# Position sums written to DRAM from ScalarE's DMA queue instead of SyncE's

### What does this kernel compute?

```python
h = _L0_tok_ref(x, mask, word_emb, pos_emb, type_emb, gamma, beta)      # B, S, D = 128, 128, 256
h = h + _L0_attn_ref(_layernorm(h), Wq, Wk, Wv, Eq, Ek, Ev)
h = h + _L0_ffn_ref(_layernorm(h), W_r, W_k, W_v, mu_r, mu_k)

# inside _L0_attn_ref, 16 heads of 16
rel = clip(r[:, None] - r[None, :], -64, 64) + 64
a_q, a_k, a_v = Eq[rel], Ek[rel], Ev[rel]
content = einsum('bhld,bhmd->bhlm', q, k)
rel_k = einsum('bhld,lmd->bhlm', q, a_k)
rel_q = einsum('bhmd,lmd->bhlm', k, a_q)
attn = softmax((content + rel_k + rel_q + einsum('lmd,lmd->lm', a_q, a_k)) * scale)
out = einsum('bhlm,bhmd->bhld', attn, v) + einsum('bhlm,lmd->bhld', attn, a_v)
```

### What was edited?

The step `weigh_rel_out` is taken out of SyncE's program. ScalarE, which had a step of that name for the copy, issues the write itself right after the copy of each piece, with the same waits: for the group before's reads of `o_dram` ahead of piece 0, and for the end of its own copy. The reads stay with SyncE.

```diff
@@ block.sync
-            def weigh_rel_out(g, c):
-
-                if c == 0 and past(g):
-                    sp.wait_ge(orel_in, 64 * g)
-                    apart(sp)
-                bank, n = place("weigh_rel", g, c)
-                sp.wait_ge(empty[bank], n + 1)
-                apart(sp)
-                sp.dma_start(o_dram[c].rearrange("d j n -> j d n"), oav[:, 512 * c:512 * (c + 1)]).then_inc(oav_out[c], 16)
-
@@ run(dict(...)) of block.sync
-                     orel_load=orel_load, weigh_rel_out=weigh_rel_out, store=store))
+                     orel_load=orel_load, store=store))
@@ block.scalar, weigh_rel_out
                 act.wait_ge(full[bank], n + 1)
                 copy(oav[:, 512 * c:512 * (c + 1)], ps[bank][:, :]).then_inc(empty[bank], 1)
+                if c == 0 and past(g):
+                    act.wait_ge(orel_in, 64 * g)
+                    apart(act)
+                act.wait_ge(empty[bank], n + 1)
+                apart(act)
+                act.dma_start(o_dram[c].rearrange("d j n -> j d n"), oav[:, 512 * c:512 * (c + 1)]).then_inc(oav_out[c], 16)
```

### Where does the old version spend its time?

The page is one execution under the profiler, slowest core; times in us unless marked ns, Lnnn a source line. Parts: engine busy times, 40 slices in busy tenths (PEclk is TensorE's granted clock), DMA queues, the critical chain, the costliest instruction groups (busy, mean ns, idle before and its releaser), DMA issues.

```text
span 341.4 us, 9660 instructions; the slowest of 8 cores (334.6 to 341.4 us)
## 1 busy us (share of the span) xinstructions
PE 280.1 (82%) x3810; PEld 234.6 (69%) x3810; DVE 225.8 (66%) x880; ACT 166.4 (49%) x306; POOL 127.2 (37%) x132
## 2 busy tenths in 40 slices
PE   0585633899995899799999897999999999976395
PEld 0362433877984696588988775798889799865384
DVE  6946745576761477998839559887027987632863
ACT  5025333534563494246666661666648355833252
POOL 5124110048772604586368017454000687200200
PEclk9997856599998999899999999999999999999589
DMA  5642798005498240335942320379324000023002
GB/s 147 189 136 73 173 200 171 2 2 175 122 189 134 55 121 20 108 87 131 223 73 73 121 61 2 101 195 193 71 77 149 29 2 3 3 88 98 2 23 100
DMA packets 25290, 33.47 MB, mean 98 GB/s; under 512 B 10811, under 2 KB 20667, under 8 KB 23582
## 3 DMA queue, kind: packets, MB, share of 16 engines
q1 hardware_dynamic: 24478, 30.77, 36.5%
q0 software_dynamic: 768, 2.10, 2.5%
HBM read 20.28 MB, written 12.58 MB: 96 GB/s over the span
## 4 chain that ended last, share of the span: by engine, by line
PE 51%; DMA 22%; DVE 9%; issue 8%; SPq 3%; ACT 3%; POOL 2%; DVEq 0%; POOLq 0%; ACTq 0%
PE ps L951 17%; DMA o_dram<-split 9%; PE ps L972 7%; PE ps L1064 7%; PE ps L965 7%; PE ps L1089 4%; PE ps L1113 3%; DMA idty<-in_ids 3%; PE ps L1050 3%; DMA q_dram<-split 3%; DVE rq L834 2%; DMA qs<-q_dram 2%; PE ps L1037 2%; DMA orel<-o_dram 2%; SPq L410 2%
## 5 line engine op out<-in xcount | busy, mean ns | idle before, releaser
L539 POOL TENSOR_TENSOR rq<-rq,mx 128x512 f32<-128x512 f32 x64 | 66.2, 1049 | 58.1 <-DVE mx L834 57.9
L1064 PE MATMUL ps<-ks,qs 96*128 96x128 bf16 x256 | 62.3, 281 | 5.2 <-DVE mx L834 4.4
L951 PE MATMUL ps<-ident,rk 128*128 128x128 f32 x256 | 62.9, 293 | 0.0
L834 DVE CUSTOM_DVE_ANT_0 rq<-ps,rq 128x128 f32<-128x128 f32 x256 | 57.6, 283 | 6.7 <-PE ps L951 6.6
L634 ACT ACTIVATE rk<-ps 128x512 f32<-128x512 f32 x64 | 40.7, 648 | 33.1 <-PE ps L951 33.0
L556 ACT ACTIVATE split<-ps 128x512 bf16<-128x512 f32 (+1 forms) x48 | 28.0, 593 | 39.5 <-DVE ps L803 17.3
L951 PEld LDWEIGHTS ps<-ident,rk 128*128 128x128 f32 x256 | 36.8, 144 | 5.6 <-issue 2.9
L511 POOL TENSOR_TENSOR rstd<-veps,neghalf 128x2 f32<-128x2 f32 x24 | 18.2, 759 | 58.5 <-DVE veps L772 58.5
L951 PE MATMUL ps<-ident,rq 128*128 128x128 f32 x256 | 38.4, 274 | 0.2 <-ACT rk L634 0.2
L1064 PEld LDWEIGHTS ps<-ks,qs 96*128 96x128 bf16 x256 | 29.9, 117 | 12.3 <-DVE mx L834 6.8
L556 ACT ACTIVATE rq<-ps 128x512 f32<-128x512 f32 x47 | 25.2, 602 | 26.5 <-PE ps L1037 26.5
(11 more groups left out here) (99 smaller groups left out, 509.0 us busy)
## 6 DMA issues: line engine op xcount, KB each, us to landing
o_dram<-split SPq DMA_DIRECT2D x16, 256.0 KB
k_dram<-split SPq DMA_DIRECT2D x8, 384.0 KB, 4.1
ks<-k_dram SPq DMA_DIRECT2D x8, 384.0 KB, 4.8
q_dram<-split SPq DMA_DIRECT2D x8, 384.0 KB, 2.8
qs<-q_dram SPq DMA_DIRECT2D x8, 384.0 KB, 6.4
ks<-k_dram SPq DMA_DIRECT2D x8, 256.0 KB, 6.5
qs<-q_dram SPq DMA_DIRECT2D x8, 256.0 KB, 8.2
orel<-o_dram SPq DMA_DIRECT2D x16, 128.0 KB, 4.4
```

What stands on the lines that cost most here:

```text
L539: gps.tensor_tensor(part_, part_, mx[:, GB * u:GB * (u + 1)].unsqueeze(2).broadcast_to([P, GB, S]), ALU.subtract).then_inc(centred, 1)
L834: ins = vec.tensor_tensor_reduce(out=rq3[:, n, :], in0=ps[bank][:, b * S:(b + 1) * S], in1=rq3[:, n, :], scale=1.0, scalar=LOWEST, op0=ALU ...
L951: return mm(dst, src, ident[:, :], is_transpose=True, **kw)
L1064: mm(dst, qs4[0:KR, u, :, b], ks4[g % 2][0:KR, u, :, b], start=True, stop=False)
```

### How fast was the old version?

| | |
|---|---|
| time, median of 3 runs | 344.28 us (343.08 to 347.75) |
| profiled execution, span of the slowest core (core 6) | 341.4 us |
| spans of the 8 cores | 334.6 to 341.4 us |
| mean granted TensorE clock of the cores | 0.932 to 0.952 |
| TensorE busy | 280.1 us (82%) |
| VectorE busy | 225.8 us (66%) |
| ScalarE busy | 166.4 us (49%) |
| GpSimd busy | 127.2 us (37%) |
| chain that ended last: TensorE | 51% |
| chain that ended last: DMA | 22% |
| of it the writes `o_dram<-split` | 9% |
| bytes through SyncE's DMA queue | 30.77 MB of 33.47 MB |

### Faster or slower?

The kernel now needs 0.72% more time.

The changed kernel takes 347.28 us (median of 20 runs, 345.03 to 350.46), the kernel before beside it 344.71 us (median of 20 runs). The ratio is 1.0072, 95% interval 1.0051 to 1.0093: about 2.5 us slower, where 0.5 us slower was forecast.

A forecast was written before the change was run, and what follows sets the result against it. The prediction took the DRAM round trip of the position sums as the bound where the change acts: 344.3 us, less 0.5 for the earlier fourth write, plus 1 for ScalarE's issues, gives 344.8 us, range 341.5 to 348.0.

The forecast's parts named there:

- the earlier fourth write: Last group: fourth write issued some 2.2 us sooner waits in line, lands at 312.0 instead of 312.5 us; gain 0.5 us.
- ScalarE's time: 16 added issues, 10 us, mostly in idle time; delayed score drains in first three groups, 0.3 us each, 1 us in all.
- this risk: Last group: reads on a queue of their own mix with the writes and may take back some of the 0.5 us.
- Its way to a faster kernel: Other DMA engines, or writes not waiting for reads: fourth write lands 2.2 us earlier, a little won in earlier groups; 341.5 us.
- each write uses few engines: Between the last group's reads, about 4 to 5 of 16 engines carry the writes; DMA share 0.28, 106 GB/s.
- The round trip was worked out for the last group alone: Position sums' DRAM round trip sets the time; last group's reads start at 304.46, 306.94, 309.51 and about 312.5 us.

### Why was the prediction right in direction and too small in size?

The time, 347.28 us, lies in the range of 341.5 to 348.0 us, and the direction was right: a loss that the earlier fourth write doesn't pay for. But 0.5 us was forecast and 2.5 us came. The forecast loss was all ScalarE's time, and most of the measured one has another cause, so the direction was in part luck.

The main cause of the outcome: the writes of the position sums used to stand in SyncE's queue, in line with that queue's stores and reads; from ScalarE's queue they leave as soon as they are copied and run beside them, and the round trip that VectorE and TensorE wait for gets longer. From the copy of the first piece to the landing of the last read it grew from 18.80 to 20.60 us in group 1 and from 18.64 to 19.25 us in group 0 (means of 8 cores), and TensorE was 1.8 and 1.1 us later over these stages. With only group 1's four writes in ScalarE's queue that group's trip took 20.43 us and the kernel 1.0063 times the time before; with ScalarE held up for as long but no DMA moved the trip took 18.83 us and the kernel 1.0008 times (0.9973 to 1.0043).

What the 1.8 us of group 1 consist of is shown in part. With all reads held back until the fourth write has landed, that write landed 17.39 us after the first copy instead of 18.31 (16.51 before). With the two stores that stand ahead of the writes moved to another place, the trip took 19.66 us instead of 20.60. Each gives back 0.9 us. But with the stores moved and all writes still in SyncE's queue the trip was 0.9 us longer too, 19.72 us. So it isn't the second queue as such that costs in group 1. The old line, in which the stores held the first write back until two had gathered, was the fastest order measured, and the change gives it up. Why the writes move more slowly when they leave one by one is open. In group 0, without stores, the last write landed at 16.32 us before, 16.90 after and 16.33 with the reads held back, so the loss of its trip is what reads beside the writes take. TensorE lost more there (1.1 us) than the trip did (0.6); the rest isn't explained.

- **The earlier fourth write of the last group: right that it brings little, 0.5 us too much.** The prediction took the writes to go one behind another at 2.5 us each, whoever issues them, so that a write issued 2.2 us sooner lands 0.5 us sooner. It was issued at once (306.47, its copy at 305.76) and nothing came: the last group's trip takes 17.60 us, before 17.58. The reads, now served beside the writes, took the 0.5 us back: with the reads held back, the fourth write landed 14.72 us after the first copy instead of 15.27. The prediction named this risk without a price. Its way to a faster kernel had the writes served next to the reads without waiting for them; they were served so, and the reads cost the last write 0.6 us. That each write uses few engines was right: in group 1 of the kernel before, the first write's landing is told in four parts (189.95, 190.72, 191.13 and 191.20 us). The Trainium skill, page "DMA: Bandwidth & Descriptors", section "Why a DMA increments its semaphore by 16 and not by 1", says that a copy is split over the largest number of engines, up to 16, that divides its slowest dimension on both sides, and for copies issued from SyncE or ScalarE over the lowest-numbered ones; the slowest dimension of this write is 4, and the four landings agree.
- **ScalarE's time, 1 us for the 16 issues: right, if anything too much.** The issues take 0.53 us each. A kernel with ScalarE held up for that long and no DMA moved was slower by 0.08% (-0.27% to 0.43%), and its trace shows 0.7 us of TensorE's time.
- **The step that failed is the term that was missing: what the second queue takes from the transfers beside it.** The sum had it only as something that "may take some back" of the 0.5 us in the last group. It was largest in group 1, for whose round trip the sum had no term. There, SyncE stores group 0's result (512 packets of 1024 bytes) just ahead of the writes. Before, those packets went by in 2.7 us (183.68 to 186.43) and the writes followed. After, they run beside the writes and take 6.8 us (185.18 to 191.97), and the second write, issued at 187.27, lands at 197.0, 9.7 us later instead of 8.0 (185.74 to 193.76). With those stores moved elsewhere, ScalarE's queue cost nothing in group 1: 19.66 us against 19.72 us with SyncE's, both longer than the 18.80 us of the kernel before. The Trainium skill has the rule in the same page, section "Queues, rings and completion order": each engine takes turns between the queues that have work for it. By that rule the packets of each queue wait for those of the other. The trace agrees for the stores, which took 6.8 us instead of 2.7. For the second write, which lands 5.73 us after the first where it was 2.49 us before, turns with the stores are not all: it landed 5 us after their last packet had started (191.97 to 197.0).
- **The round trip was worked out for the last group alone, though it also bounds groups 0 and 1.** There the profile of before already showed VectorE waiting for the last read: in group 1 the normalization (VectorE, `h`) began at 201.69 us, after 4.04 us of idle time and 0.1 us after the read had landed, and it stands ahead of the next group's maxima. A trip 1.80 us longer came out as 1.76 us of TensorE's. For these groups the prediction counted only ScalarE's issues.

Two effects on TensorE that look larger and are not what lasts: the block of instructions that came late (stall 2.2 to 3.2 us instead of 0.5 to 1.7) and the lower clock behind it (1.2 GHz for some microseconds). They cost 2.7 us at once, but the wait for the round trip gave 0.9 us of it back, and with the stall back at 0.5 to 1.4 us by moving the stores the kernel still took 1.0075 times the time before, as the new place of the stores costs 0.9 us of trip by itself. How much of the 1.8 us would be left if the stall alone were removed and nothing else moved, no run shows.

Open is also whether ScalarE's time has a share in group 0's loss. Its trip took 18.64, 18.59 and 18.41 us in three kernels with SyncE's writes and 19.25, 19.20 and 19.54 us in three with ScalarE's; with ScalarE only held up it was 19.04 us, between the two.

### What carries over to other kernels?

Moving a DMA to another engine's queue takes it out of a line; here its packets and those of the first queue then slowed each other. So look for what it will run beside, and for who waits for the last transfer of the round trip, in every stage and not only at the end. An order in one queue can be worth more than an earlier issue: here stores, writes and reads in one line were faster than two lines, though one write waited 2.4 us for its turn to be issued. When a run moves something out of the way, make the same move in the kernel before as well: without it the stores would have been taken for harmless. And when a stall is found beside a slowdown, lay the lateness of the same instruction over the whole program: what is given back at the next wait was not the cost.

### What did the runs show of the hardware?

- Instruction blocks compete with data. Before the stall in group 1, the 16,384-byte block started 5.1 to 6.3 us after the one before it in the changed kernel, 3.5 to 4.5 us in the kernel before and 3.4 to 3.9 us in the changed kernel with the stores moved, and TensorE stood still until 1.3 to 1.6 us after its landing, at the same matmul in every core.
- A DMA of 2 KB in 128 packets of 16 bytes, issued from ScalarE beside each 256 KB write of SyncE's, made the round trips 1.5 to 2.3 us longer, ScalarE's waits and issues included.
- Four writes of 256 KB in one queue took longer when they left one by one: in group 1 of the kernel before 2.49, 2.56 and 2.97 us from landing to landing behind two stores, 3.10, 3.21 and 3.25 us without them (means of 8 cores).
- The four parts of a write don't end together: in group 1 of the kernel before within 1.3 us (189.95 to 191.20), of the kernel after within 3.4 us (193.56 to 197.0 for the second write).
